# A graph convolution that gathers by rows of 128 edges instead of by tiles

## Chip, cores and metric

The kernel runs on one core of a Trainium2 chip. The metric is device time in microseconds (us) of one execution, lower is better.

## What is computed

There are 12,500 nodes with 256 features, and 200,000 edges (`src`, `dst`) that come sorted by `dst`. After a layer norm come two graph convolutions over these edges, a batch norm, and then an attention over 131,072 other edges that gates four expert networks. The change lies in the convolutions:

```python
def gcn_conv(x, W, b, src, dst, num_nodes):
    loop = jnp.arange(num_nodes)                      # self-loops
    src, dst = concatenate([src, loop]), concatenate([dst, loop])
    deg  = segment_sum(ones, dst); dinv = rsqrt(deg)
    norm = dinv[src] * dinv[dst]
    xw   = x @ W
    return segment_sum(xw[src] * norm[:, None], dst, num_nodes) + b

h = gcn_conv(layernorm(x), W1, b1, src, dst, N)       # 256 -> 512
h = gcn_conv(h, W2, b2, src, dst, N)                  # 512 -> 256
x = x + batch_norm(h, gamma, beta)
x = x + ffn(layernorm(x), ...)                        # attention on other edges, experts
```

Both convolutions are done on 256 columns: the first one sums its inputs before it multiplies by the weights, the second one after.

## The kernel before

**Windows, rows, tiles.** The nodes are cut into `NW` = 98 windows of 128. The sorted edges lie in HBM as rows of 128 (`src_rows`, `dst_rows`), of which `columns_of(E_GNN)` gives 1563. A window begins and ends inside a row, so a row that holds the end of one window and the start of the next is needed for both. The kernel works on tiles: a tile is one row for one window, and a row that two windows share makes two tiles. `tiles_bound` puts the number of tiles at a fixed 1664; those behind the last real one are padding.

**One tile.** GpSimd gathers 128 node rows of 1 KB from the table `rows` in HBM, one for each edge of the row, with one indirect DMA into `got`. VectorE makes `hot`, a 128x128 matrix that has a one where an edge's `dst` is the node of the window. TensorE multiplies them in fp32 (two passes, so two matrix instructions for a tile) into PSUM, and VectorE adds the 128x256 result to the window of `Z` in SBUF.

**Sets and slots.** Four tiles (`QT`) make a set, called k below; `got` holds 8 sets (`SLOTS`). In `convolve` (the second convolution, names `v_`) the loop `rounds` runs over the 416 sets on every engine:

- ScalarE (L949) copies the indices of four sets at a time from `gnn_idx` into the small buffer `ring`, and waits for TensorE before it overwrites it.
- GpSimd (L963) waits for these indices and for TensorE to be done with set k-8, then issues four gathers. The semaphore `s_got[s]` counts what lands.
- TensorE (L1033) waits for `hot`, for `s_got[s]`, and for the additions of set k-2, then multiplies the four tiles. Its operands have fixed addresses.
- VectorE makes `hot` for set k+2 (L973), loads the eight window numbers of two sets into registers (L140), waits for the products and adds them (L1003). It also marks the second graph's edges (L985, L988), which TensorE counts (L1021).

The first convolution, `convolve_and_sort` (names `u_`), does the same (L1112, L1333, L1127, L1144), but VectorE's order is written out by hand: between the sets stand the steps of a sort of the 131,072 other edges (`exchange`, L1157 and L1158, and some that go over TensorE's transposes and ScalarE's copies). Its input is loaded by SyncE at the start, and its output goes through HBM at the end.

**Ahead of it.** `lay_out` works out for each of the 1664 tiles its window (`win_row`, by `window_row`, L333 and L336) and its row of edges. GpSimd gathers these rows of `src_rows` and of `dst_rows` by tile (L814, 13 blocks of 128 tiles, so 26 gathers). At the same time VectorE scales `Z` (L545), and SyncE writes it as the table. The rows are then transposed and become `gnn_idx` and `gnn_lo` (L874 to L879).

Of the kernel before, what the change touches and what calls it, by code (L numbers as in the profile page):

```python
# [22 lines left out]
P = 128  # L23
# [27 lines left out]
def blocks_bound(edges):  # L51
    return (tiles_bound(edges) + P - 1) // P * P

# [267 lines left out]
def window_row(nc, c, dve, pe, ps, ntb, after, s_row, s_rowd, s_win, win_row):  # L321

    chunk = 416
    row = ps[:, 3, :]
    assert ntb % chunk == 0
    if pe:
        pe.wait_ge(s_row, 1)
    for q in range(ntb // chunk):
        at = slice(q * chunk, (q + 1) * chunk)
        if pe:  # L330
            if q:
                pe.wait_ge(s_win, q)
            nc.tensor.matmul(row[:, 0:chunk], c["ones"][0:NW, :], after[0:NW, at], start=True, stop=True).then_inc(s_rowd, 1)  # L333
        else:
            dve.wait_ge(s_rowd, q + 1)
            nc.vector.tensor_scalar(win_row[0:1, at], row[0:1, 0:chunk], float(NW - 1), None, ALU.min).then_inc(s_win, 1)  # L336


# [90 lines left out]
def group_edges(nc, c, ps, deg, src, dst, pairs_list, src_rows, dst_rows):  # L429
# [4 lines left out]
    with ExitStack() as ctx:  # L434
# [15 lines left out]
        back = sb("back", [P, cols0, 2], I32)  # L450
# [300 lines left out]
def lay_out(nc, c, ps, Z, deg, dinv, rstd, table, src_rows, dst_rows, idx, lo_f, win_row):  # L751
# [4 lines left out]
    blocks = ntb // P  # L756
    with ExitStack() as ctx:
# [3 lines left out]
        def sem(name):  # L761
# [11 lines left out]
        ends = sb("ends", [P, 1])  # L773
# [11 lines left out]
        got = sb("got", [P, 2, blocks, P], I32)  # L785
# [8 lines left out]
            sem(x) for x in ("dve", "iota", "cnt", "ends", "endc", "row", "rowd", "win", "rowi", "got", "bf", "tr", "out"))  # L794
        with nc.Block() as block:
            @block.sync
            def _(sp):
                for g in range(GROUPS):
# [9 lines left out]
            def _(pool):  # L808
# [3 lines left out]
                for b in range(blocks):  # L812
                    for n, rows in enumerate((src_rows, dst_rows)):
                        nc.gpsimd.indirect_dma_start(  # L814
                            out=got[:, n, b, :], out_offset=None, in_=rows,
                            in_offset=bass.IndirectOffsetOnAxis(ap=row_i[:, b:b + 1], axis=0)).then_inc(s_got, 16)

            @block.vector
            def _(dve):
# [6 lines left out]
                def by_window(x):  # L826
                    return x[:, :, None].to_broadcast([P, blocks, NW])
                me.did(v.memset(zero_r[:, :], 0.0))
# [15 lines left out]
                me.link(v.tensor_tensor(shift[:, :], shift[:, :], rows_r[:, :], ALU.add))  # L844
                dve.sem_inc(s_ends)
# [14 lines left out]
                me.link(v.tensor_copy(ends[0:NW, :], small[0:NW, 1:2]))  # L860
                v.tensor_scalar(after[0:NW, :], step_f[0:NW, :], ends[0:NW, 0:1], None, ALU.is_ge).then_inc(s_row, 1)
# [7 lines left out]
                window_row(nc, c, dve, None, ps, ntb, after, s_row, s_rowd, s_win, win_row)  # L869
                dve.wait_ge(s_got, 32 * blocks)  # L870
                for b in range(blocks):
                    if b >= 2:
                        dve.wait_ge(s_tr, b - 1)
                    v.tensor_copy(back_f[:, b % 2, 0, :], got[:, 0, b, :])  # L874
                    v.tensor_scalar(back_f[:, b % 2, 1, :], got[:, 1, b, :], node_c[:, b:b + 1], None,
# [6 lines left out]
            def _(pe):  # L882
                nc.tensor.matmul(ps[:, 0, 0:NW], c["ones"][:, :], deg[:, :], start=True, stop=True).then_inc(s_cnt, 1)
                pe.wait_ge(s_ends, 1)
                nc.tensor.matmul(small[0:NW, 1:2], ends_r[0:1, :], c["ones"][0:1, 0:1], start=True, stop=True).then_inc(s_endc, 1)
                window_row(nc, c, None, pe, ps, ntb, after, s_row, s_rowd, s_win, win_row)
# [24 lines left out]

CT = 5
# [1440 lines left out]
```

## Time and profile before

| | |
|---|---|
| median of 3 runs | 6892.45 us (6889.54 to 6893.43) |
| the profiled execution | 6892.8 us |
| its span in the profile | 6891.1 us |
| TensorE clock granted over the span | 0.813 |
| TensorE busy | 4184.5 us (61%) |
| VectorE busy | 3490.6 us (51%) |
| GpSimd busy | 4530.6 us (66%) |
| ScalarE busy | 606.0 us (9%) |
| HBM traffic | 702 MB, 102 GB/s over the span |

The profile is of one execution. An engine is busy while it works on an instruction; register, branch and semaphore instructions and the issue of DMAs do not count as busy, so an engine may be at its limit while it shows idle gaps. "PEld" is TensorE's load of weights. A name with a q (PEldq, DVEq, SPq) is the engine's queue, where register instructions run. "Idle before" names what ended the gap ahead of an instruction; "issue" there means that nothing in the profile was waited for. The two convolutions take some 2120 and 2080 us of the span.

### The profile page before, as it was taken

The numbers are of one execution on the slowest core, as the hardware profiler recorded it, in microseconds if no ns is written. First come the engines' busy times: TensorE is split into PE (matmuls) and PEld (weight loads), VectorE is DVE, ScalarE is ACT, GpSimd is POOL, SyncE is SP. The second block draws the span as 40 slices with busy tenths as digits, with TensorE's granted clock in tenths as the row PEclk, the third lists the DMA queues.
The fourth block names the chain that finished last, engine by engine and source line by source line (L and its number), as shares of the span: only waits on it lengthen the run. The fifth ranks groups of instructions, "written<-read, shape, count | busy, mean of one in ns | idle before, by whom it ended". The sixth has DMA issues, their size and how long they took to land. (4 is left out here: it accounts for less than half of the span.)

```text
span 6891.1 us, 60643 instructions
## 1 busy us (share of the span) xinstructions
PE 4184.5 (61%) x15985; PEld 3244.6 (47%) x15985; DVE 3490.6 (51%) x6702; ACT 606.0 (9%) x1648; POOL 4530.6 (66%) x4693
## 2 busy tenths in 40 slices
PE   0255555555655585655555565656079999999800
PEld 0133334343433364444444444444078888888700
DVE  4566555555554465555555555555921222222249
ACT  1000000000000010000000000002212222222200
POOL 5677777777777707777777777770017777777750
PEclk9988787878777787777777877778559999999955
DMA  3333333333333323333333333331522222222256
GB/s 102 116 101 103 103 104 103 104 103 104 104 109 105 105 92 105 105 105 105 105 105 105 105 105 105 105 105 30 190 52 56 63 63 75 66 70 63 67 201 262
DMA packets 372516, 701.92 MB, mean 102 GB/s; under 512 B 99930, under 2 KB 235334, under 8 KB 370950
## 3 DMA queue, kind: packets, MB, share of 16 engines
q0 software_dynamic: 202848, 456.45, 23.4%
q1 hardware_dynamic: 154334, 215.11, 9.4%
q10 hardware_dynamic: 15208, 28.99, 1.1%
q8 instruction: 41, 0.67, 0.0%
q14 instruction: 85, 0.70, 0.0%
HBM read 569.07 MB, written 132.75 MB: 102 GB/s over the span
## 5 line engine op out<-in xcount | busy, mean ns | idle before, releaser
L963 POOL DMA_INDIRECT v_got<-rows,v_ring x1664 | 1572.8, 945 | 660.9 <-issue 494.9
L1112 POOL DMA_INDIRECT u_got<-rows,u_ring x1664 | 1610.4, 968 | 506.7 <-issue 488.1
L1333 PE MATMUL ps<-u_got,u_hot 128*128 128x256 f32 x3328 | 1171.4, 514 | 935.4 <-issue 690.6
L1033 PE MATMUL ps<-v_got,v_hot 128*128 128x256 f32 x3328 | 1175.2, 515 | 849.7 <-DMA v_got<-rows,v_ring 652.0
L1333 PEld LDWEIGHTS ps<-u_got,u_hot 128*128 128x128 f32 x3328 | 819.6, 258 | 1282.5 <-issue 877.9
L1033 PEld LDWEIGHTS ps<-v_got,v_hot 128*128 128x128 f32 x3328 | 807.4, 254 | 1138.5 <-DVE Z L1003 948.9
L1807 POOL DMA_INDIRECT a_got<-rows,ffn_idx x1122 | 1081.0, 963 | 342.0 <-issue 342.0
L1144 DVE TENSOR_TENSOR Z<-Z,ps 128x256 f32 x1664 | 699.1, 420 | 939.0 <-PE ps L1333 757.0
L1003 DVE TENSOR_TENSOR Z<-Z,ps 128x256 f32 x1664 | 699.5, 420 | 856.4 <-PE ps L1033 673.4
L1910 PE MATMUL ps<-a_xt,a_w 128*128 128x256 f32 x3136 | 703.5, 380 | 9.2 <-DMA a_b2r<-in_L_ffn_b 9.2
L1921 PE MATMUL ps<-a_w,a_hid 128*128 128x256 f32 x3136 | 700.8, 379 | 0.0
L2060 DVE TENSOR_TENSOR a_y<-ps,a_b2r 128x512 f32<-128x512 f32 x196 | 135.5, 691 | 1071.0 <-PE ps L1921 987.7
L1910 PEld LDWEIGHTS ps<-a_xt,a_w 128*128 128x128 f32 x3136 | 593.8, 191 | 88.7 <-DMA a_b2r<-in_L_ffn_b 9.6
L1921 PEld LDWEIGHTS ps<-a_w,a_hid 128*128 128x128 f32 x3136 | 595.9, 190 | 80.9
L1862 ACT ACTIVATE a_hid<-ps,a_b1c 128x256 f32<-128x256 f32 x784 | 327.4, 470 | 1028.2 <-PE ps L1910 1028.1
L1798 POOL IOTA a_node_i<- 128x98 int32 x1 | 0.2, 210 | 468.7 <-POOLq L117 468.7
L1127 DVE TENSOR_TENSOR u_hot<-ps,gnn_lo 128x512 f32<-128x512 f32 x416 | 283.8, 682 | 3.1 <-ACT ps L1357 1.1
L973 DVE TENSOR_TENSOR v_hot<-ps,gnn_lo 128x512 f32<-128x512 f32 x416 | 282.6, 680 | 4.1 <-ACT ps L943 4.1
L949 ACT COPY v_ring<-gnn_idx 128x16 uint32 (+1 forms) x104 | 21.1, 203 | 2024.9 <-PE ps L1033 2024.9
L1367 ACT COPY u_ring<-gnn_idx 128x16 uint32<-128x16 uint32 x104 | 21.1, 203 | 1835.9 <-PE ps L1333 1835.9
L2257 DVE SCALAR_TENSOR_TENSOR g_res<-g_y,g_gates,g_res 128x256 f32<-128x256 f32 x392 | 172.8, 482 | 12.2 <-DVE g_res L2257 0.6
L665 POOL DMA_INDIRECT d_near<-in_dst,d_row_i x98 | 118.2, 1206 | 85.8 <-DVEq L709 56.3
(366 smaller groups left out, 2804.9 us busy)
## 6 DMA issues: line engine op xcount, KB each, us to landing
made<-a_y SPq DMA_DIRECT2D x49, 1024.0 KB, 4.6
g_y<-made SPq DMA_DIRECT2D x49, 1024.0 KB, 7.9
u_got<-rows,u_ring POOLq DMA_INDIRECT x1664, 2.7
v_got<-rows,v_ring POOLq DMA_INDIRECT x1664, 2.7
a_got<-rows,ffn_idx POOLq DMA_INDIRECT x1122
places<-a_rows ACTq DMA_DIRECT2D x11, 1224.0 KB, 5.7
rows<-Z SPq DMA_DIRECT2D x7, 1792.0 KB, 12.2
rows<-Z SPq DMA_DIRECT2D x49, 256.0 KB, 2.2
```

Of the source, the lines that this page charges most:

```text
L963: nc.gpsimd.indirect_dma_start(out=got[:, s, j, :], out_offset=None, in_=table, in_offset=bass.IndirectOffsetOnAxis(ap=ring[:, s, j:j + 1] ...
L973: nc.vector.tensor_tensor(hot[:, s % 4, :, :], steps[:, None, :].to_broadcast([P, QT, P]), lo_f[:, bass.ds(k * QT, QT), None].to_broadcast ...
L1003: nc.vector.tensor_tensor(z, z, part[:, s % 2, j:j + 1, :], ALU.add).then_inc(s_add, 1)
L1033: m = nc.tensor.matmul(part[:, s % 2, j, :], hot[:, s % 4, j, :], got[:, s, j, :], start=True, stop=True)
L1112: nc.gpsimd.indirect_dma_start(out=got[:, s, j, :], out_offset=None, in_=table, in_offset=bass.IndirectOffsetOnAxis(ap=ring[:, s, j:j + 1] ...
L1127: v.tensor_tensor(hot[:, k % 4, :, :], steps[:, None, :].to_broadcast([P, QT, P]), lo_f[:, k * QT:(k + 1) * QT, None].to_broadcast([P, QT, ...
L1144: v.tensor_tensor(z, z, part[:, k % 2, j:j + 1, :], ALU.add).then_inc(s_add, 1)
L1333: m = nc.tensor.matmul(part[:, k % 2, j, :], hot[:, k % 4, j, :], got[:, s, j, :], start=True, stop=True)
L1807: nc.gpsimd.indirect_dma_start(out=got[:, k % DEEP, j, :], out_offset=None, in_=table, in_offset=bass.IndirectOffsetOnAxis(ap=idx[:, at:at ...
L1862: m = nc.scalar.activation(hid[:, e % 2, f, :, :], up[:, g, a, :, :], ACT.Gelu, bias=b1c[:, e, f:f + 1])
L1910: m = nc.tensor.matmul(up[:, g, a, :, :], w1[:, e, q, f * P:(f + 1) * P], xt[:, s, q, :, :], start=(q == 0), stop=(q == KC - 1))
L1921: m = nc.tensor.matmul(yp[:, e % 2, t, :], hid[:, e % 2, f, t, :], w2[:, e, f, :], start=(f == 0), stop=(f == FC - 1))
```

## The change

A row is gathered once, though two tiles may use it. GpSimd's gathers run over rows in order: `sets_bound` gives 392 sets of four rows, 1568 gathers, for each convolution. `got` is now 32 slots of one row each. What tile uses which slot is read from tables that `lay_out` computes: `feed` holds for each set of tiles how many sets of rows must have landed and the slots of its four tiles; `freed` holds for each set of rows how many sets of tiles must be done before its slots may be written again. TensorE loads the five numbers of `feed` into registers for every set of tiles (`row_slots`). SyncE waits for each set of rows to land and passes it on to TensorE as a count, and waits for TensorE by `freed` and passes that on to GpSimd (`pass_on`). GpSimd's list is written out without a loop, and the indices come from `gnn_idx` itself, so `ring` and ScalarE's copies are gone.

In `lay_out` the rows of `src_rows` come by plain DMAs, and only `dst_rows` is gathered by tile (13 gathers). The tables add work on VectorE and TensorE. To make room, buffers of `convolve_and_sort` share memory; the sort's inputs are loaded by ScalarE's queue after its first steps, and its outputs are written by that queue too. `convolve_and_sort` has the same edits as `convolve` on GpSimd, SyncE, TensorE and ScalarE, and of it the diff below shows only what is its own. The diff, cut to its core:

```diff
+def sets_bound(edges):
+    return (columns_of(edges) + QT * SLOTS - 1) // (QT * SLOTS) * SLOTS
 
 def lay_out(...)
+                sp.dma_start(got_src[:, 0:whole_blocks, :],
+                             src_rows[0:whole_blocks * P, :].rearrange("(b q) n -> q b n", q=P)).then_inc(s_src, 16)
...
                 for b in range(blocks):
-                    for n, rows in enumerate((src_rows, dst_rows)):
-                        nc.gpsimd.indirect_dma_start(
-                            out=got[:, n, b, :], out_offset=None, in_=rows,
-                            in_offset=bass.IndirectOffsetOnAxis(ap=row_i[:, b:b + 1], axis=0)).then_inc(s_got, 16)
+                    nc.gpsimd.indirect_dma_start(
+                        out=got_dst[:, b, :], out_offset=None, in_=dst_rows,
+                        in_offset=bass.IndirectOffsetOnAxis(ap=row_i[:, b:b + 1], axis=0)).then_inc(s_got, 16)
...
+                me.did(v.memset(turn_w[:, NW - 1:NW], 0.0))
+                me.link(v.tensor_tensor(turn_w[:, 0:NW - 1], shift[:, 1:NW], shift[:, 0:NW - 1], ALU.subtract))
...
+                me.link(v.tensor_scalar(passed[0:NW, :], step_f[0:NW, 0:sets], float(QT), float(QT), ALU.mult, ALU.add))
+                me.link(v.tensor_scalar(passed[0:NW, :], passed[0:NW, :], down[0:NW, 2:3], 0.0, ALU.subtract, ALU.max))
+                v.tensor_scalar(passed[0:NW, :], passed[0:NW, :], down[0:NW, 3:4], None, ALU.min).then_inc(s_passed, 1)
...
-                window_row(nc, c, dve, None, ps, ntb, after, s_row, s_rowd, s_win, win_row)
-                dve.wait_ge(s_got, 32 * blocks)
+                for q in range(ntb // chunk):
+                    at = slice(q * chunk, (q + 1) * chunk)
+                    dve.wait_ge(s_rowd, q + 1)
+                    me.did(v.tensor_scalar(win_row[0:1, at], ps[0:1, 3, 0:chunk], float(NW - 1), None, ALU.min))
+                    me.link(v.tensor_tensor(row_of[:, :], ps[0:1, 2, 0:chunk], step_f[0:1, at], ALU.add))
+                    dve.sem_inc(s_win)
+                    me.link(v.tensor_scalar(row_n[:, at], row_of[:, :], float(rows_of - 1), None, ALU.min))
...
+                dve.wait_ge(s_src, 32)
+                dve.wait_ge(s_got, 16 * blocks)
...
+                for q in range(ntb // chunk):
...
+                    nc.tensor.matmul(ps[:, 3, 0:chunk], c["ones"][0:NW, :], after[0:NW, at], start=True, stop=True)
+                    nc.tensor.matmul(ps[0:1, 2, 0:chunk], down[0:NW, 1:2], after[0:NW, at], start=True,
+                                     stop=True).then_inc(s_rowd, 1)
 
+def issue_gathers(nc, pool, table, idx, got, s_got, s_free):
+    for g in range(sets_bound(E_GNN)):
+        if g >= SLOTS:
+            pool.wait_ge(s_free, g - SLOTS + 1)
+        for j in range(QT):
+            nc.gpsimd.indirect_dma_start(
+                out=got[:, g % SLOTS * QT + j, :], out_offset=None, in_=table,
+                in_offset=bass.IndirectOffsetOnAxis(ap=idx[:, g * QT + j:g * QT + j + 1], axis=0)).then_inc(s_got[g % SLOTS], 16)
+
+def pass_on(nc, sp, freed, s_got, s_rows, s_mm, s_free):
+    def step(g, i, s, first, last):
+        done = None
+        if past(g, 2):
+            done = sp.value_load(freed[0:1, bass.ds(g - 2, 1)], min_val=1, max_val=tiles_bound(E_GNN) // QT)
+        sp.wait_ge(s_got[s], i * (16 * QT) + 16 * QT)
+        sp.sem_inc(s_rows)
+        if done is not None:
+            sp.wait_ge(s_mm, done)
+            sp.sem_inc(s_free)
+    rounds(sp, sets_bound(E_GNN) // SLOTS, step)
+
+def row_slots(nc, feed, k):
+    at = k * (1 + QT)
+    needed = nc.tensor.value_load(feed[0:1, bass.ds(at, 1)], min_val=1, max_val=sets_bound(E_GNN))
+    slots = nc.values_load_multi_w_load_instructions(
+        feed[0:1, bass.ds(at + 1, QT)], engines=[mybir.EngineType.PE], min_val=0, max_val=SLOTS * QT - 1,
+        skip_runtime_bounds_check_because="the row's number is masked to a slot")[1]
+    return needed, slots
 
 def convolve(...)
             @block.scalar
-                        nc.scalar.copy(ring[:, s:s + HALF, :].rearrange("p s j -> p (s j)"),
-                                       idx[:, bass.ds(k * QT, HALF * QT)]).then_inc(s_idx, 1)
...
             @block.gpsimd
-                rounds(pool, n, gather)
+                issue_gathers(nc, pool, table, idx, got, s_got, s_free)
...
                 def product(k, i, s, first, last):
+                    needed, slots = row_slots(nc, feed, k)
                     pe.wait_ge(s_hot, k + 1)
-                    pe.wait_ge(s_got[s], i * (16 * QT) + 16 * QT)
+                    pe.wait_ge(s_rows, needed)
                     if past(k, 2):
                         pe.wait_ge(s_add, k * QT - QT)
                     for j in range(QT):
-                        m = nc.tensor.matmul(part[:, s % 2, j, :], hot[:, s % 4, j, :], got[:, s, j, :],
+                        m = nc.tensor.matmul(part[:, s % 2, j, :], hot[:, s % 4, j, :], got[:, bass.ds(slots[j], 1), :],
                                              start=True, stop=True)
 
 def convolve_and_sort(...)
+                dve.sem_inc(s_loops)
-                dve.wait_ge(s_ld, 32)
+                dve.wait_ge(s_ld, 16)
...
+                act.wait_ge(s_loops, 1)
+                act.dma_start(dst_i, dst.rearrange("(p n) -> p n", n=SR)).then_inc(s_ld, 16)
+                act.dma_start(src_i, src.rearrange("(p n) -> p n", n=SR)).then_inc(s_src, 16)
```

GpSimd's part of `convolve` before, where `v_got` is the buffer of gathered rows and `rows` the table; ISA and REGISTER_ALU are waits and register work:

```order
L953 UNCONDITIONAL_BRANCH
L963 DMA v_got<-rows,v_ring 128x256 x32
L905 UNCONDITIONAL_BRANCH
L905 ISA
L960 ISA
L963 DMA v_got<-rows,v_ring 128x256 x4
L960 REGISTER_ALU
L963 DMA v_got<-rows,v_ring 128x256 x4
```

and GpSimd's part of `convolve` now:

```order
L120 ISA x2
L1018 UNCONDITIONAL_BRANCH
L954 DMA v_got<-rows,gnn_idx 128x256 x1568
L1009 UNCONDITIONAL_BRANCH
L120 ISA x2
```

The loop of 32 gathers a round became one straight list of 1568, and the index operand is `gnn_idx` in place of `v_ring`.

TensorE in the loop of `convolve` before, two sets of tiles and the count that follows the second:

```order
L905 ISA
L1028 ISA
L1031 ISA
L1033 MATMUL ps<-v_got,v_hot 128x256 x4
L1026 REGISTER_ALU
L1031 ISA
L1033 MATMUL ps<-v_got,v_hot 128x256 x4
L1019 ISA
L1021 MATMUL ps<-v_hot_hi,v_hot_lo 128x98 x5
```

and TensorE in the loop of `convolve` now, the start of one set (L976 and L977 are `row_slots`; `feed` is the table):

```order
L976 ISA
L976 TENSOR_LOAD feed
L976 ISA x2
L977 ISA
L977 TENSOR_LOAD feed
L1081 REGISTER_ALU
L1085 ISA
L1087 ISA
L1087 MATMUL ps<-v_got,v_hot 128x256
L1087 ISA
L1087 MATMUL ps<-v_got,v_hot 128x256
```

Ahead of every four products stand two loads into registers with a check, and ahead of each product one instruction that works out its operand's address.

## Rows read from the trace of the kernel before

**Rows 1.** Page: busy time by engine, and the span in 40 slices.

```profile
PE 4184.5 (61%) x15985; PEld 3244.6 (47%) x15985; DVE 3490.6 (51%) x6702; ACT 606.0 (9%) x1648; POOL 4530.6 (66%) x4693
...
POOL 5677777777777707777777777770017777777750
PEclk9988787878777787777777877778559999999955
```

**Rows 2.** Page, costliest groups: gathers, first convolution and attention.

```profile
L1112 POOL DMA_INDIRECT u_got<-rows,u_ring x1664 | 1610.4, 968 | 506.7 <-issue 488.1
...
L1807 POOL DMA_INDIRECT a_got<-rows,ffn_idx x1122 | 1081.0, 963 | 342.0 <-issue 342.0
```

**Rows 3.** Source view of L963, the second convolution's gathers.

```profile
L963 POOL DMA_INDIRECT v_got<-rows,v_ring x1664: 940/946/962, 2580.6 to 4659.0; - x185
...
  issue: 494.9, 1625
...
DMA to landing us min/median/max: 2.6/2.7/3.3
```

**Rows 4.** Busy time of each engine in the two convolutions, first row is the legend.

```profile
core 0: us, PE busy (x) PEld busy (x) DVE busy (x) ACT busy (x) POOL busy (x), PEclk, DMA share, GB/s
309.40:2426.30 2116.90, 1185.54 (x3456) 836.79 (x3457) 1178.58 (x2496) 30.19 (x120) 1610.31 (x1664) 0.79 0.35 104
2580.60:4660.00 2079.40, 1232.71 (x4355) 891.44 (x4355) 1218.10 (x2488) 20.76 (x102) 1572.80 (x1664) 0.78 0.36 105
```

**Rows 5.** Timeline, second convolution: start, duration, engine, line, operation, idle before.

```profile
4201.60 0.94 POOL L963 DMA_INDIRECT v_got<-rows,v_ring  x1 [0.30 <-issue]
...
4202.11 3.44 PE L1033 MATMUL ps<-v_got,v_hot 128*128 128x256 f32 x8 [2.43 <-DVE Z L1003]
...
4205.69 2.11 DVE L1003 TENSOR_TENSOR Z<-Z,ps 128x256 f32 x4 [2.41 <-PE ps L1033]
...
4207.01 1.99 PE L1033 MATMUL ps<-v_got,v_hot 128*128 128x256 f32 x8 [1.24 <-DMA v_got<-rows,v_ring]
```

**Rows 6.** Timeline, end of the first convolution.

```profile
2425.29 0.95 POOL L1112 DMA_INDIRECT u_got<-rows,u_ring  x1 [0.30 <-issue]
...
2428.43 1.97 PE L1333 MATMUL ps<-u_got,u_hot 128*128 128x256 f32 x8 [1.45 <-issue]
2430.54 2.11 DVE L1144 TENSOR_TENSOR Z<-Z,ps 128x256 f32 x4 [1.31 <-PE ps L1333]
```

**Rows 7.** Source view of L2310: each engine loads one register from SBUF.

```profile
L2310 DVEq TENSOR_LOAD <-windows_fall x1: 559/559/559, 218.4 to 218.4; - x1
L2310 PEldq TENSOR_LOAD <-windows_fall x1: 488/488/488, 218.4 to 218.4; - x1
L2310 SPq FUSED_REGOPS  x1: 192/192/192, 218.9 to 218.9; - x1
L2310 SPq SEQ_ASSERT  x1: 37/37/37, 219.1 to 219.1; - x1
```

**Rows 8.** Source view of L140: VectorE loads eight registers at once.

```profile
L140 DVEq TENSOR_LOAD <-gnn_win x416: 593/598/620, 308.5 to 4657.0; - x139
...
L140 DVEq FUSED_REGOPS  x50: 57/57/57, 2628.4 to 4586.7; - x50
```

**Rows 9.** Tile view of u_X: one half of a sorting exchange.

```profile
L1157 DVE TENSOR_TENSOR u_X<-u_X x154: 682/684/726, 404.9 to 1979.0; 128x512 f32<-128x512 f32 x154
```

**Rows 10.** Timeline, the end of lay_out.

```profile
239.82 26.70 DVE L545 TENSOR_TENSOR Z<-Z,rstd 128x3584 f32<-128x3584 f32 x7
...
252.44 3.49 POOL L814 DMA_INDIRECT t_got<-src_rows,t_row_i  x1 [0.30 <-issue]
...
271.29 0.58 DVE L336 TENSOR_SCALAR gnn_win<-ps 1x416 int32<-1x416 f32 x1 [1.85 <-PE ps L333]
...
271.92 1.75 PE L333 MATMUL ps<-t_after,ones 98*128 98x416 f32 x2 [0.67 <-DVE gnn_win L336]
...
286.40 0.23 DVE L874 CAST t_back_f<-t_got 128x128 f32<-128x128 int32 x1 [12.11 <-DMA t_got<-dst_rows,t_row_i]
```

More of the change, by code:

```diff
@@ L318, in load_edges @@
     return 32 if rest else 16
[L321 to L336, printed above, removed]
 SR = E_FFN // P
@@ L748, in _, with lay_out @@
                 nc.tensor.matmul(moved, corner[:, :], first[:, 1:NW + 1], start=False, stop=True).then_inc(s_moved, 1)
-def lay_out(nc, c, ps, Z, deg, dinv, rstd, table, src_rows, dst_rows, idx, lo_f, win_row):
+def lay_out(nc, c, ps, Z, deg, dinv, rstd, table, src_rows, dst_rows, idx, lo_f, win_row, feed, freed):
     ntb = blocks_bound(E_GNN)
     blocks = ntb // P
+    rows_of = columns_of(E_GNN)
+    whole_blocks, rest = rows_of // P, rows_of % P
+    sets = sets_bound(E_GNN)
+    chunk = 416
+    assert ntb % chunk == 0 and chunk <= BANK and sets <= BANK and whole_blocks + 1 == blocks
     with ExitStack() as ctx:
@@ L772, in lay_out @@
         zero_r = sb("zero_r", [P, NW])
-        ends = sb("ends", [P, 1])
+        turn_w = sb("turn_w", [P, NW])
+        down = sb("down", [P, 4])
+        row_of = sb("row_of", [1, chunk])
+        passed_n = sb("passed_n", [1, sets], I32)
         own_i = sb("own_i", [P, blocks], I32)
@@ L884, in _ @@
                 pe.wait_ge(s_ends, 1)
-                nc.tensor.matmul(small[0:NW, 1:2], ends_r[0:1, :], c["ones"][0:1, 0:1], start=True, stop=True).then_inc(s_endc, 1)
-                window_row(nc, c, None, pe, ps, ntb, after, s_row, s_rowd, s_win, win_row)
+                for m, row in enumerate((ends_r, turn_w, first_r, rows_r)):
+                    turn = nc.tensor.matmul(small[0:NW, m:m + 1], row[0:1, :], c["ones"][0:1, 0:1], start=True, stop=True)
+                turn.then_inc(s_endc, 1)
+                pe.wait_ge(s_row, 1)
+                for q in range(ntb // chunk):
+                    at = slice(q * chunk, (q + 1) * chunk)
+                    if q:
+                        pe.wait_ge(s_win, q)
+                    nc.tensor.matmul(ps[:, 3, 0:chunk], c["ones"][0:NW, :], after[0:NW, at], start=True, stop=True)
+                    nc.tensor.matmul(ps[0:1, 2, 0:chunk], down[0:NW, 1:2], after[0:NW, at], start=True,
+                                     stop=True).then_inc(s_rowd, 1)
+                pe.wait_ge(s_passed, 1)
+                nc.tensor.matmul(ps[:, 1, 0:sets], c["ones"][0:NW, :], passed[0:NW, :], start=True, stop=True).then_inc(s_sum, 1)
                 for b in range(blocks):
@@ L1042, with convolve_and_sort @@
 BACK_LAG = 7
-def convolve_and_sort(nc, c, ps, table, Z, idx, lo_f, win_row, src, dst, merged, ffn_idx, same, ends, dst_hi, dst_lo):
+def convolve_and_sort(nc, c, ps, table, Z, idx, lo_f, win_row, feed, freed, src, dst, merged, ffn_idx, same, ends, dst_hi, dst_lo):
     head, head_row, dst0, whole = ends
```

181 lines of the change are left out of this document (80 added, 101 removed).

## The prediction

> **What bounds the kernel now.** Start with the page's slices [rows 1]: from the third slice to the 27th, GpSimd shows 7 tenths, with one gap, the stage between the convolutions. A steady 7 can still be a limit, so the groups come next. The first convolution's 1664 gathers are busy 968 ns each, and almost all idle time ahead of them is "issue", a wait for nothing that the trace shows [rows 2]. The second convolution says the same: 946 ns, 494.9 us of "issue" over 1625 gathers, 0.3 us each [rows 3]. So GpSimd takes 0.95 + 0.30 = 1.25 us for a gather. The windows check it: from 2580.6 to 4660.0 is 2079.4 us, divided by 1664 it is 1.250 us, with nothing left over; the first convolution takes 2116.9 us, 1.272 us a gather [rows 4]. In the same windows TensorE is busy 1185 and 1233 us, VectorE 1179 and 1218 us, and the DMA engines 0.36 of the time. GpSimd's issue of gathers bounds both convolutions; a set of four takes 5.00 us.
>
> TensorE is the one that comes nearest. Its four tiles take 1.99 us when the clock is at the higher level and 3.44 us at the lower; both occur side by side [rows 5], and the clock averages 0.78 [rows 4].
>
> **The change, part by part.**
>
> *Gathers.* The sorted rows number 1563; 392 sets of four make 1568 gathers in place of 1664, 96 fewer in each convolution. At 1.25 us this gives 120.0 us each, **240 us** in all. Is the pace kept when the loop is written out as one list? The attention's 1122 gathers are such a list, with a column of a wide index table as operand: 963 + 305 = 1.268 us [rows 2]. If the second convolution took that pace, it would lose 1568 x 0.018 = 28 us; I take 1.25, since a gather and the gap behind it read the same there, and keep 28 us for the range.
>
> *What the first convolution has above 1.25.* 2116.9 - 1664 x 1.25 = 37 us. The second has none, and it differs by the sort's VectorE work. In lay_out the row at 252.44 shows a gather that takes 3.49 us while VectorE scales Z with instructions of 26.70 / 7 = 3.8 us [rows 10], so VectorE's long instructions on SBUF hold gathers back. The Trainium skill's page "SBUF — State Buffer" (section "SBUF: two separate sides") names a mechanism for this: GpSimd cannot write descriptors while VectorE runs an instruction in a two-port mode. By that rule the number of such instructions sets the excess, and not the number of gathers; were it a cost by gather, 2 us more would go. The sort keeps its instructions, so I keep the 37 us. The bounds are 0 and 37 us kept.
>
> *TensorE's table.* Each set of tiles now begins with a load of one register and a load of four. Before, one register costs TensorE 488 ns, and a check behind a load 192 + 37 ns [rows 7]. For four, VectorE's rows bound it: 559 ns for one register, 598 ns for eight [rows 7, 8]; so 0.49 to 0.53 us, I take 0.50. Together 0.49 + 0.50 + 0.23 = 1.22 us for each of 416 sets, on TensorE's queue. The address instruction ahead of each product (57 ns on VectorE [rows 8]) lies behind the product before it.
>
> Is 1.22 us on the path? A set of tiles now has on average 392 x 5.0 / 416 = 4.71 us. At the higher level TensorE needs 1.99 + 1.22 = 3.2 us. At the lower it needs 3.44 + 1.22 = 4.66 us, in the second convolution 0.2 us more for the counts. It just fits, and on average (half and half, as in rows 5) it needs some 4.1 us. The cover is thin at the lower level, which is the first rival. I cost it at nothing in the steady part: while TensorE waits for a set, its loads are done. The Trainium skill's page "DMA: Bandwidth & Descriptors" (section "Latency and other measured facts") puts a floor of about 600 ns under such a load. By it two loads and the check are 1.43 us, a set at the lower level 4.87 us, above 4.71, and up to 0.16 x 416 = 67 us would come back in each convolution; TensorE's own row is 488 ns, below that floor, and the measurement decides.
>
> *The relay over SyncE.* One load of about 0.5 us and its check for each 5.0 us; the wait for rows and the wait for TensorE stand in one list, so set g+1 is announced only when the tiles of set g-2 are done, and GpSimd, eight sets back, has six sets of slack (30 us). It adds a fraction of a microsecond from landing to product, once at each end. ScalarE's copies were off the path; their removal gives nothing but the 0.2 us before the first gather.
>
> *The end of each convolution.* Before, the last gather issues from 2425.29, the last product starts 2.2 us after its end, and additions end at 2432.65, 6.4 us after GpSimd [rows 6]. Now the last set, the 392nd, is padding; the one before, which lands 5 us earlier, is needed by the last three sets of tiles at once (by the inputs there are 1658 real tiles, so all padding is there too). They cannot run while it is missing: 5.0 - 2.2 = 2.8 us before GpSimd's end they start, take 3 x (2 to 3.5 + 0.5) us, and the additions 2.1 us more [rows 6]. That ends 7 to 11 us after GpSimd, so **+3.5 us** each, **+7**; bounds +1 and +12.
>
> *lay_out.* 13 gathers go, but the last ones were not all the path: the chain is now VectorE's. Before, four rounds of product and copy follow the scaling, three of them 1.75 + 0.58 + 0.1 = 2.43 us apart, and the transposes begin at 286.40 after the gathers land [rows 10]. Now each round has two products (3.4 us at these rows' rate) and two VectorE instructions (1.2 us), so 4.7 us; from 266.5, plus 1.3 us for the new small ones ahead of the scaling, the four rounds end near 283, and eight instructions on one partition, 0.4 to 1.8 us, follow: about 288.5. Gathering `dst_rows` alone ends well before that, since half of 26 is left. So **+2 us**; bounds -10 (all is faster) and +10 (each new instruction twice as long).
>
> *The sort.* Its input now arrives some 5 us after VectorE asks for it. That is a stall of VectorE inside the 30 us of slack; VectorE needs 2 x 0.68 for an exchange [rows 9] + 0.68 + 2.11 [rows 5] + gaps of 0.3 = 4.5 us where a set has an exchange, below 4.71, and far less where none stands. Nothing.
>
> **Sum.** 6892.8 - 240 + 7 + 2 = 6661.8, call it **6661 us**; the profiled execution stands 0.35 us above the median of the runs.
>
> **The rivals.**
> 1. *TensorE falls behind where windows are small.* Window sizes fall along the list, so shared rows gather at its end: with 8 rows to a window nine tiles come from eight rows, and a set of tiles has 5.0 x 8 / 9 = 4.44 us. If the clock stays low there and the loads are exposed, TensorE needs 4.7 to 4.9 us, 0.3 to 0.4 us too long over some 150 sets: 40 to 60 us in each convolution, and slots don't help at the end. Time about 6740. For it: the lower level occurs in half of the sets. Against: the products at the higher level stand behind the shorter gap, 1.24 us against 2.43 us [rows 5], and such gaps get shorter. 13%.
> 2. *TensorE's register work becomes the bound, and it is slower than before.* Place: the start of each set of tiles, where two loads stand in front of the products. It decides at 4196.3 / 832 = 5.04 us a set, the two windows over all sets [rows 4]. If every set runs at the lower level and nothing overlaps, a set needs 3.44 + 1.22 + 0.24 for four address instructions + some 0.2 for waits = 5.1 us in the first convolution, and 5.3 in the second with the counts: 416 x 10.4 = 4326 us, 130 more than now. With the 9 us of the tail and of lay_out, the time is 6892.8 + 130 + 9 = 7032. Against: TensorE is busy only 1185.54 / 416 = 2.85 us a set [rows 4]; its lower level does not hold for every set. 5%.
> 3. *The gathers saved don't show, since something else paces them.* DMA share 0.36 and landing in 2.6 to 3.3 us [rows 3, 4] speak against it, and then time stays: 6900. 3%.
>
> **How the numbers follow.** Forecast 79%, rival 1 13%, rival 2 5%, rival 3 3%. The forecast's own range is 6638 to 6690 (the tail at +1 and lay_out at -10, with some of the 37 us gone; or the list's pace of 1.268). To hold 8 in 10 with rival 1 partly inside, the range is **6638 to 6725**. A measurement of this kernel tells about 0.2%, 14 us, from no change. Faster by more than that: forecast, rival 1 and a few cases between, 0.93; same 0.02; slower 0.05.
>
> **What would show it.** Right: 1568 gathers in each convolution, 1.25 us apart in the second (window 1960 us), some 1.27 in the first; "issue" still ahead of them; TensorE's waits on the relay, not on its own loads; TENSOR_LOAD on its queue near 0.5 us, twice a set; transposes of lay_out from 286 to 291. Wrong: GpSimd waiting for SyncE's count in the second half of a convolution (rival 1 or 2), TensorE's "issue" gaps over 1 us at each set, or a tail over 12 us behind the last gather.

## The result, and the profile after

The changed kernel takes 6650.31 us, median of 4 runs (6647.79 to 6661.39), against 6892.94 us (6889.54 to 6894.25) for the kernel before: a ratio of 0.9652, 95% interval 0.9635 to 0.9669. The profiled execution took 6661.4 us, with a span of 6659.5 us. The page, busy time, slices and the two groups of gathers:

```profile
PE 4162.9 (63%) x16001; PEld 3220.3 (48%) x16002; DVE 3489.8 (52%) x6722; ACT 565.2 (8%) x1440; POOL 4343.3 (65%) x4488
...
POOL 5577777777777617777777777740047777777750
...
L954 POOL DMA_INDIRECT v_got<-rows,gnn_idx x1568 | 1485.5, 947 | 632.2 <-issue 477.6
L954 POOL DMA_INDIRECT u_got<-rows,gnn_idx x1568 | 1516.9, 967 | 477.8 <-issue 477.8
```

GpSimd's idle time ahead of a gather is again "issue", 0.3 us for each of 1568, and for nothing else in the first convolution; no gather waits for SyncE's count. (The 154 us beside it in the second is the stage between the convolutions, as before.) The windows from the first gather to the end of the last:

```profile
core 0: us, PE busy (x) PEld busy (x) DVE busy (x) ACT busy (x) POOL busy (x), PEclk, DMA share, GB/s
310.80:2305.20 1994.40, 1175.75 (x3449) 825.55 (x3449) 1173.74 (x2492) 9.86 (x18) 1516.79 (x1568) 0.78 0.36 105
2459.80:4422.90 1963.10, 1204.28 (x4339) 873.43 (x4340) 1210.37 (x2482) 0.00 (x0) 1485.45 (x1568) 0.79 0.36 105
```

They answer to [rows 4]: 1994.4 us where 2116.9 stood, 1963.1 where 2079.4 stood, so 122.5 and 116.3 us less. TensorE now waits for the relay over SyncE, the waits by who ended them (total, times, longest):

```profile
PE ps L1087 <- SPq L966: 380.9, 154, 7.2
...
PE ps L1369 <- SPq L966: 245.2, 82, 9.4
```

These are waits for rows; before the change they stood under DMA. The end of the first convolution, in order of time, answers to [rows 6]:

```profile
2303.05 7.27 PE L1369 MATMUL ps<-u_got,u_hot 128*128 x24 [2.12 <-issue]
...
2304.29 0.95 POOL L954 DMA_INDIRECT u_got<-rows,gnn_idx  x1 [0.30 <-issue]
...
2305.97 2.11 DVE L1179 TENSOR_TENSOR Z<-Z,ps 128x256 f32 x4 [2.18 <-PE ps L1369]
...
2308.60 2.11 DVE L1179 TENSOR_TENSOR Z<-Z,ps 128x256 f32 x4 [0.52 <-PE ps L1369]
2310.92 2.11 DVE L1179 TENSOR_TENSOR Z<-Z,ps 128x256 f32 x4 [0.21 <-DVE Z L1179]
```

The last gather ends at 2305.24. The last three sets of tiles run as one block of 24 matrix instructions of 7.27 us, and the additions end at 2313.03, 7.8 us behind the last gather where it was 6.4. In the second convolution the copy behind the last addition (`hist`) starts 8.8 us after the last gather's end, and 7.7 us before the change. The end of lay_out, which answers to [rows 10]:

```profile
273.90 0.58 DVE L880 TENSOR_SCALAR gnn_win<-ps 1x416 int32<-1x416 f32 x1 [2.94 <-PE ps L919]
...
276.78 1.54 PE L919 MATMUL ps<-t_after,t_down 98*1 98x416 f32 x2
...
284.60 1.01 DVE L885 TENSOR_SCALAR feed<-t_step_i 1x1664 int32<-1x1664 int32 x1
...
287.81 0.21 DVE L899 CAST t_back_f<-t_got_src 128x128 f32<-128x128 int32 x1
...
310.76 0.96 POOL L954 DMA_INDIRECT u_got<-rows,gnn_idx  x1 [0.16 <-issue]
```

The rounds stand 4.53 us apart, the transposes begin at 287.81 (286.40 before), and the first gather at 310.76. The table's loads on TensorE's queue, the one register (L976) with its check:

```profile
L976 PEldq FUSED_REGOPS  x1182: 46/151/165, 310.0 to 4423.9; - x197
L976 PEldq TENSOR_LOAD <-feed x832: 300/307/873, 309.6 to 4423.5; - x167
L976 PEldq SEQ_ASSERT  x832: 18/18/24, 310.2 to 4424.1; - x167
```

the four registers (L977):

```profile
L977 PEldq TENSOR_LOAD <-feed x832: 335/1006/1110, 310.3 to 4424.1; - x167
```

and where the two stand in one set of the second convolution, beside the products before them (TensorE's timeline, and both source views cut to this stretch):

```profile
2987.59 3.77 PE L1087 MATMUL ps<-v_got,v_hot 128*128 x8 [1.86 <-DVE Z L1057]
...
L976 PEldq TENSOR_LOAD <-feed x1: 306/306/306, 2988.9 to 2988.9; - x1
...
L977 PEldq TENSOR_LOAD <-feed x1: 1006/1006/1006, 2989.6 to 2989.6; - x1
```

These eight products, at the lower clock level, take 3.77 us and end at 2991.36. The loads for the next set end at 2990.6, while these products still run.

A later profile of the same kernel (`after_again` below, median of 5 runs 6649.28 us, 6644.55 to 6652.71) has a span of 6647.4 us and the windows

```profile
311.10:2302.90 1991.80, 1170.47 (x3446) 822.24 (x3447) 1174.55 (x2492) 9.84 (x18) 1514.51 (x1568) 0.78 0.37 105
2456.90:4416.40 1959.50, 1202.77 (x4339) 867.26 (x4340) 1210.54 (x2482) 0.00 (x0) 1482.20 (x1568) 0.79 0.37 105
```

so 125.1 and 119.9 us less than before. The gathers of its first convolution in the source view are

```profile
L954 POOL DMA_INDIRECT u_got<-rows,gnn_idx x1568: 942/946/2985, 311.1 to 2302.0; - x196
```

The median is 946 ns, as in the second convolution. What the first has above 1.25 us a gather lies in a few long ones. Of the 12 us between the two spans (6659.5 - 6647.4), 6 lie in these windows (2.6 + 3.6) and 6 in the attention's gathers (1428.6 us there, 1422.3 us here). They belong to that execution and not to the change.

### The profile page after: what moved, and what is told of

It is laid out like the page before. It is cut to its first block and busy times, and to the rows that moved or that the text cites. A ratio compares the mean times of both kernels' runs of the same rounds, so it can differ in the third digit from the quotient of the medians.

```text
span 6659.5 us, 70314 instructions
## 1 busy us (share of the span) xinstructions
PE 4162.9 (63%) x16001; PEld 3220.3 (48%) x16002; DVE 3489.8 (52%) x6722; ACT 565.2 (8%) x1440; POOL 4343.3 (65%) x4488
## 5 line engine op out<-in xcount | busy, mean ns | idle before, releaser
L954 POOL DMA_INDIRECT v_got<-rows,gnn_idx x1568 | 1485.5, 947 | 632.2 <-issue 477.6
L954 POOL DMA_INDIRECT u_got<-rows,gnn_idx x1568 | 1516.9, 967 | 477.8 <-issue 477.8
L1369 PE MATMUL ps<-u_got,u_hot 128*128 x3328 | 1164.0, 512 | 821.3 <-issue 365.6
L1087 PE MATMUL ps<-v_got,v_hot 128*128 x3328 | 1142.1, 505 | 715.0 <-SPq L966 380.9
L1697 ACT ACTIVATE b_sq<-Z 128x256 f32 (+1 forms) x98 | 40.7, 416 | 2071.2 <-DVE Z L1643 2046.5
L1042 DVE TENSOR_TENSOR v_hot_lo<-ps,dst_lo 128x640 bf16<-128x640 f32 x208 | 169.9, 817 | 0.0
```

Source lines behind the costliest of these rows:

```text
L954: nc.gpsimd.indirect_dma_start(out=got[:, g % SLOTS * QT + j, :], out_offset=None, in_=table, in_offset=bass.IndirectOffsetOnAxis(ap=idx[: ...
L1087: m = nc.tensor.matmul(part[:, s % 2, j, :], hot[:, s % 4, j, :], got[:, bass.ds(slots[j], 1), :], start=True, stop=True)
L1369: m = nc.tensor.matmul(part[:, k % 2, j, :], hot[:, k % 4, j, :], got[:, bass.ds(slots[j], 1), :], start=True, stop=True)
```

## Experiments

Each was run beside the kernel before on one chip, but not all on the same chip: the kernel before took between 6889.7 and 6896.5 us beside them. A few us between two of these kernels can come from that, except between `aligned_between`, `after_again` and `loads_thrice`, which share a chip. Four kernels came first.

**Do the loads lie on the path?** `loads_twice`: TensorE reads its table twice for each set of tiles.

```diff
+def row_slots_twice(nc, feed, k):
+    row_slots(nc, feed, k)
+    return row_slots(nc, feed, k)
...
-                    needed, slots = row_slots(nc, feed, k)
+                    needed, slots = row_slots_twice(nc, feed, k)
```

> TensorE loads its two table entries twice for every set of tiles, so some 1.6 us of register work are added to each of 832 sets (one pass of it takes about 1.6 us on TensorE's queue in the changed kernel's trace). Theory (the loads lie in TensorE's wait for rows): a set has 4.71 us, and a backlogged set would need about 5.4 us at the lower clock level and 4.1 us at the higher, 4.7 us in the mean, so the cover is just used up: 0 to +100 us on 6650. Rival (the loads are on the path of every set): +1.6 x 832 = +1330 us. Rival (half of them are): +650 us.

`one_more_load`: one more load of one register, with its check, written into `row_slots`.

```diff
+    nc.tensor.value_load(feed[0:1, bass.ds(at, 1)], min_val=1, max_val=sets_bound(E_GNN))
     needed = nc.tensor.value_load(feed[0:1, bass.ds(at, 1)], min_val=1, max_val=sets_bound(E_GNN))
```

> One more load of one register, with its check, for every set of tiles, about 0.55 us of queue time. Theory (hidden): within 10 us of the changed kernel. Rival (on the path of every set): +0.55 x 832 = +458 us. If TensorE is already the bound where windows are small, something between, +20 to +100 us.

`fixed_table`: constants for the table in the first convolution. The output is not that of the reference, since tiles take rows by an even spread.

```diff
-                        needed, slots = row_slots(nc, feed, k)
+                        needed, slots = fixed_slots(k)
...
-                pass_on(nc, sp, freed, s_got, s_rows, s_mm, s_free)
+                for g in range(sets_bound(E_GNN)):
+                    sp.wait_ge(s_got[g % SLOTS], (g // SLOTS + 1) * 16 * QT)
+                    sp.sem_inc(s_rows)
+                    if g >= 2:
+                        sp.wait_ge(s_mm, fixed_done(g - 2))
+                        sp.sem_inc(s_free)
```

> In the first convolution the slots and the counts are constants from a formula that shares rows evenly, so neither TensorE nor SyncE loads anything there; what is left out is the table's real order, so sums go to wrong windows. Theory: the loads cost nothing in the steady part, the first convolution's gathers still take about 1994 us, and the time is within 10 us of the changed kernel. Rival (loads or relay cost part of each set): the first convolution gets 20 us or more shorter.

Measured: 6650.56 us (6648.65 to 6652.66), 6654.55 us (6650.52 to 6658.25) and 6649.04 us (6647.44 to 6650.80). None clearly differs from the changed kernel. The first two turned out to be the same experiment: the program kept 1664 loads of one register and 832 of four in `loads_twice`, as the four registers of the first pass are not used. So each adds one load with its check, about 0.65 us a set (in `one_more_load` the three loads of the first set start at 308.7, 309.4 and 310.0), and not 1.6 us; the claim that the cover would be just used up was not tested by it. What follows is that 0.65 us more is free, and that taking all loads out of the first convolution gives nothing: there the loads and SyncE's part are not on the path. In the second convolution of `loads_twice`, 12 of 1568 gathers are released by SyncE's count (6 in `one_more_load`, none in the changed kernel), each after the usual 0.3 us, so it costs nothing yet.

**Why do three loads of four registers in four take 1.0 us?** The table has five words a set, so the four slots start at word 5k + 1, at a multiple of four words in one set of four. `aligned_feed` keeps the slots in a table of their own.

```diff
-    at = k * (1 + QT)
-    needed = nc.tensor.value_load(feed[0:1, bass.ds(at, 1)], min_val=1, max_val=sets_bound(E_GNN))
+    needed = nc.tensor.value_load(feed[0:1, bass.ds(k + tiles_bound(E_GNN), 1)], min_val=1, max_val=sets_bound(E_GNN))
...
-        feed[0:1, bass.ds(at + 1, QT)], engines=[mybir.EngineType.PE], min_val=0, max_val=SLOTS * QT - 1,
+        feed[0:1, bass.ds(k * QT, QT)], engines=[mybir.EngineType.PE], min_val=0, max_val=SLOTS * QT - 1,
```

> The table is laid out so that the four slots of a set start at a multiple of 16 bytes; before, one set in four did. In the changed kernel's trace a load of four registers took 1.0 us in 624 sets and 0.34 us in 208, just one in four. Theory (address of the first word decides): all 832 take 0.34 us, TensorE's queue loses 0.5 us a set in the mean, and the time is the same within 10 us, since they are hidden. Rival (something else makes three of four long): still 1.0 us in three of four.

Its loads of four registers, from the source view:

```profile
L975 PEldq TENSOR_LOAD <-feed x832: 325/330/1100, 308.7 to 4415.4; - x167
```

Median 330 ns where it was 1006; 831 of the 832 are now below 400 ns. In the changed kernel the short ones are every fourth set, those whose first word 5k + 1 is a multiple of four. The time, 6648.58 us (6646.49 to 6648.95), is the same. The address decides how long the load takes, and here it costs nothing.

**How much cover is left?** `loads_thrice` reads three times, by the same kind of edit as `loads_twice`.

> TensorE loads its table entries three times for every set of tiles: two passes more than the change, some 3.2 us more of queue time a set. Twice cost nothing. Theory (a set has 4.71 us, the queue's work of one pass is 1.6 us, and it overlaps the products before it by 1.1 us at the higher clock level and 2.0 us at the lower): a set needs 2.0 + 4.8 - 1.1 = 5.7 us or 3.5 + 4.8 - 2.0 = 6.3 us, so TensorE becomes the bound: 832 x (6.0 - 4.71) = +1070 us at most, +800 us at least. GpSimd then waits for SyncE's count. Rival (TensorE's queue overlaps all of it): no change.

It took 6808.17 us (6807.69 to 6814.26), 158 us more than the change: slower, but far less than expected, since its loads of one register (source view) are

```profile
L976 PEldq TENSOR_LOAD <-feed x2496: 295/300/538, 308.2 to 4583.9; - x192
```

three for each set, and those of four registers are still 832, so it adds some 1.3 us a set. The gathers, by group:

```profile
L954 POOL DMA_INDIRECT u_got<-rows,gnn_idx x1568 | 1515.9, 967 | 477.5 <-issue 477.5
L954 POOL DMA_INDIRECT v_got<-rows,gnn_idx x1568 | 1482.1, 945 | 768.4 <-issue 443.4 <-SPq L969 170.6 <-ACTq L1016 154.3
```

The first convolution is unchanged (1515.9 + 477.5 = 1993.4 us). The second, which also counts marks on TensorE, takes 1482.1 + 768.4 - 154.3 = 2096 us, and here GpSimd waits for SyncE's count, L969. That is 2096 / 416 = 5.04 us a set. Three stretches of 200 us show where the time goes, columns as above:

```profile
2459.00:2659.00 200.00, 117.46 (x399) 84.28 (x399) 109.08 (x227) 0.00 (x0) 151.28 (x161) 0.76 0.37 105
3059.00:3259.00 200.00, 125.68 (x412) 90.19 (x413) 112.24 (x232) 0.00 (x0) 142.88 (x153) 0.73 0.34 99
4059.00:4259.00 200.00, 124.04 (x405) 88.95 (x406) 113.21 (x234) 0.00 (x0) 132.53 (x141) 0.73 0.32 92
```

TensorE's pace is about the same in all of them, some 5.1 us a set (39 `hot` matrices in 200 us), while GpSimd still gathers at full pace in the first (161) and slows down later, when it waits for SyncE's count, that is for free slots. So this is the second rival's place, the start of every set of tiles, and not only the small windows at the end, though fewer gathers fit beside a set there (141). Its profiled execution has a span of 6812.4 us, 165 more than `after_again`. The second convolution's gathers make 137 of that (2096 - 1959.5); the rest lies behind the last gather, where TensorE still works off the sets it is behind: its last matrix instruction of the convolution starts at 4587.2, 34 us after the last gather's end at 4553.1, and at 4424.2 in `after_again`, 8 us after 4416.4. `aligned_thrice` adds the aligned table to it (both edits above).

> As loads_thrice, with the slots at multiples of 16 bytes. In loads_thrice the program kept only the one-register loads of the two extra passes (their results for four registers are unused, and it has 2496 loads of one register and 832 of four), so it adds 1.3 us of queue time a set and not 3.2 us; the first convolution kept its 1993 us and the second rose from 1963 to 2096 us, 5.04 us a set. Theory (TensorE's queue is the bound there): the alignment takes 0.67 us from three sets in four, 0.5 us in the mean, the second convolution falls by 0.5 x 416 = 208 us at most and stops at GpSimd's 1963 us, so the time returns to 6650 to 6680. Rival (something else than TensorE's queue makes the second convolution long): 6808 again.

It took 6655.37 us (6650.54 to 6658.27), and the wait for SyncE is gone:

```profile
L953 POOL DMA_INDIRECT v_got<-rows,gnn_idx x1568 | 1483.6, 946 | 633.5 <-issue 477.5 <-ACTq L1014 156.0
```

The half microsecond saved a set brought TensorE back under GpSimd; the kernel before took 6896.48 us on this chip, so the ratio, 0.9647, is that of the changed kernel. So the time of TensorE's queue was on the path in `loads_thrice`. Some 1.3 - 0.5 = 0.8 us a set more than the changed kernel is free, and the cover in the second convolution ends between that and 1.3 us. The overlap that was assumed in the expectation of `loads_thrice` is not borne out, though: with 1.3 us in place of 3.2 its sums give 3.8 and 4.4 us a set, which would have cost nothing. TensorE there also waits 145.5 us for VectorE's additions, in 104 sets; how the 5.04 us are made up was not taken apart.

**Are the gathers alone worth 120 us?** `before_392` is the kernel before with 392 sets in its first convolution; the products of the last 24 are left out.

```diff
 def convolve_and_sort(...)
-    quads = tiles_bound(E_GNN) // QT
+    quads = 392
```

> The kernel before, with 392 sets in place of 416 in its first convolution (24 sets of tiles are left out of the sums). Theory (gathers alone are the bound, and tables and relay cost nothing): 96 gathers by 1.25 us, so -120 us on 6893, 6773, as much as the change gives to that convolution without the tail. Rival (part of the gain comes from the straight list or from the ring of indices that is gone): less than 120 us.

It took 6771.29 us (6767.10 to 6772.68), 118.4 us less than the kernel before beside it (6889.72). Its window of gathers, columns as above:

```profile
309.40:2307.10 1997.70, 1124.09 (x3265) 791.92 (x3265) 1124.88 (x2376) 28.98 (x114) 1520.36 (x1568) 0.78 0.36 104
```

The window is 119.2 us shorter than in [rows 4], with `ring` and loop as before. This run also drops the products and additions of 24 sets, so alone it does not tell gathers from sets of tiles. Beside the changed kernel it does: there all 416 sets of tiles stay and only the gathers fall to 1568, and the window gets as much shorter (122.5 us). So the number of gathers accounts for the gain, and no other part of the change is needed for it.

`before_list` is the kernel before with the second convolution's gathers written out.

```diff
-                rounds(pool, n, gather)
+                for g in range(quads):
+                    gather(g, g // SLOTS, g % SLOTS, g < SLOTS, False)
```

> The kernel before, with the second convolution's gathers written out as a straight list of 1664 and everything else as it was. Theory: GpSimd's pace is its own, 1.250 to 1.252 us a gather, 0 to +4 us. Rival (a straight list costs, as the 1.268 us of the attention's list might say): +30 us. Rival (the loop's register work costs): a few us less.

```profile
L963 POOL DMA_INDIRECT v_got<-rows,v_ring x1664 | 1572.5, 945 | 664.3 <-issue 494.5 <-ACT v_ring L949 160.0 <-PE ps L1034 9.7
```

945 ns a gather, as before, and 6890.33 us (6887.01 to 6896.50), ratio 0.9999 (0.9990 to 1.0009). A straight list costs nothing here, so it does not explain the attention's 1.268 us.

**Where do the 37 us above 1.25 come from?** `no_exchange` lets the sort's exchanges touch one column (the other graph's edges stay unsorted); one memset of `UT` is added.

```diff
-                    me.did(v.tensor_tensor(ta, fa, fb, ALU.min))
-                    me.did(v.tensor_tensor(tb, fa, fb, ALU.max))
+                    me.did(v.tensor_tensor(ta[:, 0:1, 0:1], fa[:, 0:1, 0:1], fb[:, 0:1, 0:1], ALU.min))
+                    me.did(v.tensor_tensor(tb[:, 0:1, 0:1], fa[:, 0:1, 0:1], fb[:, 0:1, 0:1], ALU.max))
...
+                me.did(v.memset(UT[:, :, :], 0.0))
```

> The sort's exchanges in the first convolution touch one column each in place of the whole list, so the second graph's edges stay unsorted; all waits and steps stay. Theory (VectorE's exchanges on SBUF hold GpSimd's gathers back): the first convolution's gathers fall from 1994 us to 1568 x 1.252 = 1963 us plus up to 10 us for the other sort steps, so the time falls by 20 to 31 us (the attention works on an unsorted list, its loops do not depend on it). Rival (the excess comes with the gathers of the first convolution themselves): no change.

```profile
L954 POOL DMA_INDIRECT u_got<-rows,gnn_idx x1568 | 1491.5, 951 | 477.5 <-issue 477.5
L954 POOL DMA_INDIRECT v_got<-rows,gnn_idx x1568 | 1482.2, 945 | 630.3 <-issue 477.3 <-ACTq L1009 153.0
```

The first convolution's gathers fall from 967 to 951 ns, the window from 1994.4 to 1491.5 + 477.5 = 1969 us, and the time to 6626.07 us (6624.88 to 6627.54), 24 us less. The second stays. So some 25 us of the excess are VectorE's exchanges; that the 9 us left in the first belong to its other long instructions was not tried. The excess does not go with the number of gathers: in `before_392`, with 1568 of them, it is 1997.7 - 1960 = 37.7 us, as with 1664.

**Were lay_out's gathers on the path?** `gather_src` gathers `src_rows` by tile again (its indices then stand in the order of tiles, and the convolutions sum wrong rows).

```diff
-                sp.dma_start(got_src[:, 0:whole_blocks, :],
-                             src_rows[0:whole_blocks * P, :].rearrange("(b q) n -> q b n", q=P)).then_inc(s_src, 16)
-                sp.wait_ge(s_blank, 1)
-                sp.dma_start(got_src[0:rest, whole_blocks, :], src_rows[whole_blocks * P:rows_of, :]).then_inc(s_src, 16)
...
+                    for got, rows in ((got_src, src_rows), (got_dst, dst_rows)):
```

> The changed kernel, but src_rows is gathered by tile again, so 26 gathers in lay_out in place of 13. Theory: before, the last of 26 landed at 286.4 us of the span, and VectorE's own chain in lay_out now ends at 287.8, so the gathers are again hidden or nearly: 0 to +3 us. Rival (the 13 gathers were on the path and paid for the new instructions): +10 us or more.

```profile
284.72 0.94 POOL L814 DMA_INDIRECT t_got_dst<-dst_rows,t_row_i  x1 [0.30 <-issue]
...
287.57 0.23 DVE L896 CAST t_back_f<-t_got_src 128x128 f32<-128x128 int32 x1 [1.01 <-DMA t_got_dst<-dst_rows,t_row_i]
...
310.55 0.95 POOL L951 DMA_INDIRECT u_got<-rows,gnn_idx  x1 [0.16 <-issue]
```

The last gather is issued at 284.72, lands, and the transposes begin at 287.57 after a wait of 1 us. The first gather of the convolution is at 310.55 (310.76). The time, 6645.76 us (6643.34 to 6648.12), shows no loss. In the changed kernel the 13 gathers would be hidden to within about 1 us, as VectorE's new instructions end at about the same time. In the kernel before they were on the path: VectorE waited 12.11 us for the last one [rows 10]. The change took this wait away and put as much work of VectorE in its place.

**A version that beats both.** `aligned_between` puts the four rounds of lay_out between the scalings and aligns the table.

```diff
                 for g in range(GROUPS):
                     scale_rows(nc, Z, rstd, s_z, g)
-                for q in range(ntb // chunk):
+                    q = g - 1
+                    if not 0 <= q < ntb // chunk:
+                        continue
```

> The changed kernel with two edits: the table's slots stand at multiples of 16 bytes, and the four rounds of lay_out that make win_row and the rows stand between the scalings of Z, so VectorE no longer waits for TensorE's products there (three waits of 2.94 us in the changed kernel's trace). Theory: -8.8 us for the waits, nothing for the alignment, so 6650 - 9 = 6641, which may be told from the changed kernel by the profile (first gather 9 us earlier) and hardly by time. Rival (GpSimd's gathers of dst_rows, held back by the scalings, become the end of the chain): -5 us or less.

> The changed kernel itself beside the others on the same chip, for the comparison with aligned_between: 6650, between 6645 and 6661.

```profile
246.79 0.57 DVE L882 TENSOR_SCALAR gnn_win<-ps 1x416 int32<-1x416 f32 x1
...
263.14 0.57 DVE L882 TENSOR_SCALAR gnn_win<-ps 1x416 int32<-1x416 f32 x1
...
275.38 0.21 DVE L900 CAST t_back_f<-t_got_src 128x128 f32<-128x128 int32 x1
...
298.34 0.95 POOL L955 DMA_INDIRECT u_got<-rows,gnn_idx  x1 [0.16 <-issue]
```

The rounds now run from 246.79 to 264.7 beside TensorE's products, the transposes begin at 275.38 and the first gather at 298.34, 12.8 us earlier than in its neighbour `after_again` (311.1). The times are 6641.09 us (6637.70 to 6641.88) against 6649.28 (6644.55 to 6652.71): 8.2 us less, and the two ranges do not touch. That 6641 was expected is partly luck: 12.8 us were won at the first gather where 8.8 were expected, but the second convolution's first gather came only 7.9 us earlier (2449.0 against 2456.9). The other 5 us went half in the first convolution's window and half in the stage behind it, and why is not known. With all 26 gathers the rounds could hardly have moved the transposes to 275.38, since the last one landed near 287 in `gather_src`; so the gathers taken out are worth something once VectorE's chain is shorter (this was not run).

## Why the prediction held, point by point

- **GpSimd's issue bounds both convolutions, and 96 gathers are worth 120 us in each.** Shown: -122.5 and -116.3 us in the first profile, -125.1 and -119.9 us in the second with all sets of tiles kept, and 119.2 us in `before_392` without tables and relay.
- **The pace stays 1.25 us.** Shown: 1959.5 / 1568 = 1.250 us in `after_again`, 1.252 us in the first profile, no cost in `before_list`.
- **The 37 us excess belongs to the sort and stays.** Right in kind, a little high: 1994.4 - 1960 = 34 us and 1991.8 - 1960 = 32 us are left, and `no_exchange` takes 25 of them away. That it does not follow the number of gathers is shown by `before_392` (37.7 us). This agrees with the Trainium skill's page "SBUF — State Buffer" as the prediction cited it, in that VectorE's instructions on SBUF hold gathers back; which mode they ran in no run here shows.
- **TensorE's loads cost 1.22 us of queue time a set, hidden.** Hidden is shown. The term was mis-sized: one register took 0.31 us where the row of a single load said 0.49, and four took 1.0 us in three sets of four and 0.34 in the fourth, 0.84 in the mean, where 0.50 was predicted from VectorE's rows. The durations come to 0.31 + 0.17 + 0.84 = 1.32 us, but gaps stand between the instructions: the second load starts some 0.7 us after the first, so the queue needs about 0.7 + 0.84 = 1.5 us, 0.3 more than predicted. VectorE's eight registers always start at a multiple of eight words, so its 598 ns was the row of an aligned load. The floor of 600 ns, by the Trainium skill's page "DMA: Bandwidth & Descriptors", is not borne out as a floor: medians of 307 ns for one register and 330 ns for four aligned ones on TensorE.
- **The cover was called thin; it was thicker.** This is the step that was wrong. The prediction put the loads behind the products, so that a set at the lower clock level needed 4.66 us of 4.71; with the 1.5 us measured, the same sum gives 4.9, and TensorE would have fallen behind in such sets. It did not, because the loads of a set start while the products before them still run: in the set shown above they end 0.8 us before the 3.77 us of products do. That the term came out as nothing was right for the wait for rows, which the prediction named, and lucky for the sets at the lower level. (Half of each level gives 3.9 us by the prediction's figures, not 4.1.) Some 0.8 us more was free, 1.3 us more cost 158 us, all of it through the second convolution.
- **The tail, +3.5 us each.** It was +1.4 in the first (7.8 against 6.4) and +1.1 in the second. The prediction's own 7 to 11 us behind GpSimd has its middle at +2.6, so +3.5 was already high. The last three sets took 7.3 us together, with a granted clock of 0.73, 0.64 and 1.00 (2303.0 to 2305.4, to 2308.3 and to 2310.4) and no gap for loads between them; the prediction took up to 4 us a set.
- **lay_out, +2 us.** The transposes begin 1.4 us later in the profile; the chain was VectorE's, as said, with rounds 4.53 us apart for 4.7 predicted. `gather_src` shows that the 13 gathers could have stayed beside this chain.
- **The relay and the late input of the sort, nothing.** No gather waits for SyncE or for TensorE, and `fixed_table` gains nothing.

The forecast of 6661 stands 11 us above the median. The tail's term is 4 us of that (2 x 3.5 against about 2 x 1.3), the excess, which fell by 3 to 5 us, most of the rest; what remains is below what these runs tell. The rivals: TensorE falling behind did not occur, and `loads_thrice` shows what it looks like when its register work becomes the bound. That the gathers saved do not show is out by the windows themselves.

What stays open: how much of the loads is hidden behind the products before them at each clock level was not measured over all sets, what makes up the 5.04 us of `loads_thrice`, and why the attention's gathers average more than 1.25 us was not tried.

## What to carry to other kernels

When an engine has a fixed price for each instruction and shows a constant small gap that waits for nothing, count its instructions: a change that takes away some of them is worth about their number times the pace, and machinery on other engines is free as long as the work of a set stays under that pace. Measure that cover by adding work in steps, and look in the trace at what the program kept of it, because a load whose result is unused may be gone. A small chain on one partition that waits for another engine several times belongs between long instructions that are there anyway.

## What was not expected of the hardware

A load of four registers from SBUF took 330 ns (median) when its words start at a multiple of four words of the table, and 1003 to 1006 ns (median) when three of four did not; 831 of 832 loads were short after moving the table. One register took about 300 ns in the stream of the convolution on TensorE's queue and 268 ns on SyncE's (source view of L964 in the changed kernel):

```profile
L964 SPq TENSOR_LOAD <-freed x780: 262/268/451, 322.4 to 4420.6; - x195
```

A single load of one register at 218 us of the span took 488 ns on TensorE's queue and 559 ns on VectorE's [rows 7].
